# Four-layer gated cross-attention stack: layer 1's feed-forward routing is begun inside layer 1's attention

## The chip, the cores and the metric

The kernel runs on one core of a Trainium2 chip, as one launch. The metric is the device time of that launch in microseconds (us), lower is better. Five engines work side by side and meet only at semaphores: PE (TensorE: matmuls and transposes; PEld is its weight load), DVE (VectorE), ACT (ScalarE), POOL (GpSimd) and SP (SyncE, which here only starts DMAs). Each engine runs its own instructions strictly in the order in which the program lists them; an instruction that waits for a semaphore holds up all that stand behind it on that engine.

## The reference

`x` has 16 batches of 256 tokens of 128 features, 4096 tokens, all float32. Four layers follow one another; each adds tanh(gate) times a cross-attention on 64 context tokens per batch, and then tanh(gate) times a feed-forward. The change is about layer 1:

```python
x = x + jnp.tanh(g_xattn[1]) * _L1_xattn_ref(ctx, ctx, _layernorm(x), mask, ...)   # 16 heads of 8
x = x + jnp.tanh(g_ffn[1]) * _L1_ffn_ref(_layernorm(x), proj, C1, Win1, Wout1, C2, Win2, Wout2)
# _L1_ffn_ref, x normalised again already:
a = entmax15(layernorm_noaffine(x @ proj))      # routing: 16 logits a token, their entmax
h = gelu(((([x, 1] @ Win1) * (a @ C1)) @ Wout1.T))      # 128 -> 64 -> 512
y = (([h, 1] @ Win2) * (a @ C2)) @ Wout2.T              # 512 -> 64 -> 128
```

`entmax15` sorts the 16 logits of a token, forms running sums of them and of their squares, takes a square root for each of the 16 places, finds from these the threshold and squares what stands above it. All the tokens are independent of each other in it.

## The kernel before, in words

The 4096 tokens stand on the 128 partitions as 32 tiles of 128 tokens (`NT = 32`). The feed-forward goes in 8 groups of 4 tiles (`NG = 8`, `TPG = 4`, `GW = 512` tokens). The layers run one after another; the engines' orders are written out by hand.

**Layer 1's attention** has 16 turns, one for each batch of two tiles. In the steady turn b PE does `maxima_transposes(b)`, `natural(b+1, 0)`, `shift(b)`, `output_tokens(b-1)`, `to_features(b+2)`, `values(b+1)`, `natural(b+1, 1)`, `weighted(b)`, `turned(b+1)`. DVE does `split(b)`, `added(b-2)` (the residual, L1982, and its `bn_stats`, L1896), `maxima(b+1, 0)` (L1946), `output(b-1)`, `values(b+1)`, `maxima(b+1, 1)`. ACT does two exponentials (L1297), an evacuation of features, one of outputs (L1302) and one of maxima. POOL normalises the two tiles of a later batch (L1608); after its last batch it does `similarity_rows()` (L1686 to L1691) for layer 2.

**The front of layer 1's feed-forward** comes when that attention is over: `ln_statistics(2)` on DVE and ACT for all 32 tiles, then, group by group, the normalised tiles (`norms`, DVE for groups 0 to 2, POOL L1641 for the rest), their transposes (`features`, PE L838), the evacuation to `xnT_all`, the logits (`logits`, PE L850) and their evacuation to `lg`. Entmax is done in four quarters of 8 tiles by the class `Entmax` on DVE: `variances()` (L2235 to L2243), `sorted()` (L2248 to L2254), `deltas()` (L2260 to L2270), then ACT's root (`delta_roots(q)`, L1398, another function table than Gelu), then `thresholds()` (L2276 to L2282). POOL's `squares(q)` and `gates(g)` (L1648 to L1657) make the gates of a group from it; `gates(g)` writes the one buffer `a4`. DVE does quarters 0 and 1 nearly whole before the turns of the feed-forward begin.

**A turn g of the feed-forward** on PE is, in this order: `hidden(g, 0)` (L873), `outputs(g-1)` (L888), `gate_transposes(g+1)` (L826, waits for `a4` of group g+1), `hidden(g, 1)`, `rank1(g+1)` (L855), `gates(g+1)` (L864), and the two halves of `rank2(g)` (L879). ACT evacuates both gate products and does four Gelus (L1403). DVE's `rank1(g)` (L2295) makes `z1s`, for which `hidden(g, 0)` waits; `rank2(g)` (L2300) makes `z2s`, for which `outputs(g)` waits; `output(g)` adds the residual (L1889) and takes the statistics (L1896). Between these DVE has the quarters 2 and 3. The order on DVE decides when each is late: `quarter[2].deltas()` stands between `rank2(0)` and `output(0)`, its `thresholds()` after `rank2(1)`, for gates that PE transposes in turn 3; quarter 3 is two turns further on, for gates of turn 5. ACT has `delta_roots(2)` behind turn 1 and `delta_roots(3)` behind turn 3. In turn 7 PE also transposes the first group of layer 2 (`features_s(0)`, L940), which POOL normalises (L1704) as soon as DVE has the statistics of the first 20 tiles (`better_root(settled)`, L1878 to L1880, ending in `stats_ready`).

Of the kernel before, what the change touches and what calls it, by code (L numbers as in the profile page):

```python
# [34 lines left out]
def flamingo_stack(nc, A, out):  # L35
# [22 lines left out]
    with ctx:  # L58
# [119 lines left out]
        F2S = {"xn": 3, "xT": NG, "xT_evac": NG, "lg": NG, "lg_evac": NG}  # L178
# [4 lines left out]
        T3, F3S = NG, {"xn": NG + 3, "xT": 2 * NG, "xT_evac": 2 * NG, "lg": 2 * NG}  # L183
# [96 lines left out]
        qT = vals[:, 4:8, :].rearrange("p (n a) d -> p n (a d)", n=2)  # L280
        SETTLED, MASKED_FIRST, FIRST_NORMED, FIRST_SIMILAR = NT - TPG, 6, 3 * TPG, 5 * TPG
# [8 lines left out]
        hT = scratch(big_a, 8192, 128, 4, GW)  # L290

# [84 lines left out]
        def _(pe):  # L376
# [118 lines left out]
            def narrow_attention(L, s, G, down2=None):  # L495
# [183 lines left out]

                def layer1():  # L680
# [6 lines left out]
                    for b in range(B):  # L687
                        maxima_transposes(b)
                        if b + 1 < B:
                            natural(b + 1, 0)  # L690
                        shift(b)
                        if b:
                            output_tokens(b - 1)
                        if b + 2 < B:
                            to_features(b + 2)
                        if b + 1 < B:
                            values(b + 1)
                            natural(b + 1, 1)
                        weighted(b)
                        if b + 1 < B:  # L700
                            turned(b + 1)
# [117 lines left out]
            def mumoe(features_s, similarities):  # L819
# [9 lines left out]
                def features(g):  # L829
                    if g in (0, 1, 2):  # L830
                        pe.wait_ge(front_sems.xn, g + 1)
                    else:
                        pe.wait_ge(r_xn, g - 2)
                    if g > 1:
                        pe.wait_ge(front_sems.xT_evac, g - 1)
                    at = 4 + g % 2 if g < NG - 1 else 7
                    for j in range(TPG):
                        mm = nc.tensor.transpose(bank[at][:, j * 128:(j + 1) * 128], xn[:, g % 2, j], ident[:, :])  # L838
                    mm.then_inc(front_sems.xT, 1)

                def logits(g):
                    pe.wait_ge(front_sems.xT_evac, g + 1)
                    if g > 1:
                        pe.wait_ge(front_sems.lg_evac, g - 1)
                    at = 6 + g % 2 if g < NG - 1 else 6
                    if g == NG - 1:
                        pe.wait_ge(front_sems.lg_evac, g)
                    for j in range(TPG):
                        t = TPG * g + j
                        mm = nc.tensor.matmul(bank[at][:, j * E1:(j + 1) * E1], xnT_all[:, t * 128:(t + 1) * 128], proj1,  # L850
                                              start=True, stop=True)
                    mm.then_inc(front_sems.lg, 1)
# [30 lines left out]
                def outputs(g, first=False):  # L883
                    pe.wait_ge(r_z2s, g + 1)
                    if not first:
# [6 lines left out]
                def turn(g, first=False, second=False, last=False):  # L892
                    pe.wait_ge(r_z1s, g + 1)
                    hidden(g, 0)
                    if first:
                        features(NG - 1)
                    else:
                        outputs(g - 1, first=second)
                    if not last:
# [4 lines left out]
                    if first:  # L904
                        logits(NG - 1)
                    if not last:
                        rank1(g + 1)
                        gates(g + 1)
                    if first:
                        pe.wait_ge(front_sems.lg_evac, NG)  # L910
                    rank2(g, 0)
                    if last:
# [4 lines left out]

                features(0)
                features(1)
                for g in range(NG - 1):  # L920
                    logits(g)
                    if g + 2 < NG - 1:
                        features(g + 2)
                pe.wait_ge(front_sems.xT_evac, NG - 1)
                gate_transposes(0)
                rank1(0)
                gates(0, first=True)
                turn(0, first=True)
                turn(1, second=True)
                with pe.Fori(2, NG - 1) as g:  # L930
                    turn(g)
                turn(NG - 1, last=True)
# [249 lines left out]
            pe.wait_ge(layer_done, 3)  # L1182
# [12 lines left out]
        def _(act):  # L1195
# [81 lines left out]
            def narrow_attention(L, s, scale):  # L1277
# [48 lines left out]
                if wide:  # L1326
                    act.wait_ge(e.down, NC2 * NG)
                for b in range(B):
                    exponentials(b)
                    if b + 2 < B:  # L1330
                        feature_evac(b + 2)
                    output_evac(b)
                    if wide and b + 2 < B:
# [42 lines left out]
            def mumoe(first_similar):  # L1376
# [8 lines left out]
                def feature_evac(g):  # L1385
                    act.wait_ge(front_sems.xT, g + 1)
                    nc.scalar.copy(xnT_all[:, g * GW:(g + 1) * GW], bank[4 + g % 2 if g < NG - 1 else 7][:, :]) \
                        .then_inc(front_sems.xT_evac, 1)

                def logit_evac(g):  # L1390
                    act.wait_ge(front_sems.lg, g + 1)
                    nc.scalar.copy(lg[:, TPG * g:TPG * g + TPG, 0:E1], bank[6 + g % 2 if g < NG - 1 else 6][:, 0:TPG * E1]
                                   .rearrange("p (j e) -> p j e", j=TPG)).then_inc(front_sems.lg_evac, 1)
# [6 lines left out]
                def turn(g, first=False, last=False):  # L1400
                    for c in range(4):
                        act.wait_ge(r_h, 2 * g + c // 2 + 1)
                        nc.scalar.activation(hT[:, c], bank[4 + c % 2][:, :], ACT.Gelu).then_inc(r_h_evac, 1)  # L1403
                        if c == 1:
# [1335 lines left out]
```

## Time and profile before

| | |
|---|---|
| time, median of 3 runs (lowest, highest) | 1220.93 us (1217.3, 1223.5) |
| profiled execution: time / span | 1220.49 us / 1218.5 us |
| busy: PE, PEld | 1052.1 us (86%), 641.8 us (53%) |
| busy: DVE, ACT, POOL | 767.3 us (63%), 473.2 us (39%), 359.9 us (30%) |
| mean granted TensorE clock | 0.908 of full |
| attention of layer 1 | from about 351 to 479 us of the span |
| front of its feed-forward, to the first `z1s` | 479.8 to 511.7 us |
| its eight turns, to the last `z2s` | 512.5 to 577.9 us |

The profile gives for one execution the busy time of each engine, the timeline of each instruction, and before it how long the engine stood idle and what ended that. A busy share is an average over the stages of four layers; which engine sets the pace has to be read for each stage from the timeline and from the chain of waits, which runs back from the last instruction to what released each. Matmuls of float32 are listed in two passes, so that four tiles show as eight.

### The profile page before, as it was taken

The page shows a single profiled execution, that of the slowest core. Times are in us where ns is not written, and L with a number is a line of the kernel's source. Part 1 is how long each engine was busy: PE and PEld are TensorE (multiplying, and loading weights), DVE is VectorE, ACT ScalarE, POOL GpSimd, SP SyncE. Part 2 cuts the span into 40 slices and gives each one's busy share as a digit, 9 for nine tenths or more (in the row PEclk, how much of TensorE's full clock was granted, in tenths as well). Part 3 has the DMA queues.
Part 4 walks back from the last instruction along what each step waited for, and adds up shares of the span by engine and source line. Part 5 has one row for each costly group of instructions (what it writes and reads, how often), then busy time and mean ns, then how long its engine had stood idle before and what let it go on. Part 6 is the DMA issues. An engine that isn't in the chain of part 4 may idle for free.

```text
span 1218.5 us, 17829 instructions
## 1 busy us (share of the span) xinstructions
PE 1052.1 (86%) x6290; PEld 641.8 (53%) x6290; DVE 767.3 (63%) x2233; ACT 473.2 (39%) x905; POOL 359.9 (30%) x399
## 2 busy tenths in 40 slices
PE   6989999988779996899898899999999997099980
PEld 5336666655544443634676555666645554067660
DVE  1757777768867666775577445555667777544334
ACT  1445656551014443355223333333244443065533
POOL 0050000001162254602244221200332675536661
PEclk9989999996569998599799899999999998599995
DMA  7082000012000002000001443334100011321116
GB/s 183 11 302 86 1 1 1 1 33 55 0 1 1 2 1 81 31 0 0 1 1 33 96 84 70 71 72 101 39 1 10 28 35 37 120 113 34 34 43 217
DMA packets 36164, 61.91 MB, mean 51 GB/s; under 512 B 5969, under 2 KB 20408, under 8 KB 34994
## 3 DMA queue, kind: packets, MB, share of 16 engines
q1 hardware_dynamic: 31474, 52.33, 15.9%
q0 software_dynamic: 4608, 8.50, 2.1%
q8 instruction: 49, 0.80, 0.3%
q14 instruction: 33, 0.27, 0.1%
HBM read 40.40 MB, written 21.45 MB: 51 GB/s over the span
## 4 chain that ended last, share of the span: by engine, by line
PE 60%; issue 16%; DVE 12%; ACT 4%; DMA 4%; POOL 3%; SPq 0%; DVEq 0%; POOLq 0%; ACTq 0%
PE bank L1147 6%; PE bank L534 6%; PE bank L412 5%; PE bank L455 5%; PE bank L1088 3%; PE bank L1158 3%; PE bank L597 2%; PE bank L441 2%; PE bank L448 2%; DVE nmax L1946 2%; PE bank L1104 2%; DMA big_a<-gates 2%; PE bank L392 2%; ACT att L1297 2%; PE bank L553 1%
## 5 line engine op out<-in xcount | busy, mean ns | idle before, releaser
L1088 PE MATMUL bank<-big_b 128*128 128x512 f32 x288 | 139.3, 608 | 0.0
L1946 DVE TENSOR_REDUCE nmax<-bank 128x16 f32<-128x1024 f32 x64 | 78.4, 1225 | 55.5 <-PE bank L540 36.6
L1608 POOL TENSOR_SCALAR xn<-xw,mean,rstd 128x128 f32<-128x128 f32 x64 | 51.3, 810 | 184.0 <-PE bank L515 90.5
L1495 ACT ACTIVATE att<-bank 128x512 f32<-128x512 f32 (+1 forms) x72 | 43.0, 597 | 146.4 <-PE bank L1088 146.0
L1776 POOL DMA_INDIRECT expert_outs<-big_a,big_b x80 | 77.9, 973 | 58.3 <-DVE big_a L2619 35.6
L1104 PEld LDWEIGHTS bank<-big_b,att 128*128 128x128 f32 (+1 forms) x576 | 74.0, 194 | 36.2 <-issue 19.2
L2491 DVE TENSOR_TENSOR att<-att,bank 128x512 f32<-128x512 f32 (+1 forms) x72 | 49.3, 684 | 61.1 <-PE bank L1104 58.4
L1104 PE MATMUL bank<-big_b,att 128*128 128x128 f32 (+1 forms) x576 | 79.3, 281 | 7.7 <-DVE xw L1889 4.6
L1889 DVE SCALAR_TENSOR_TENSOR xw<-bank,tg,xw 128x128 f32<-128x128 f32 (+3 forms) x80 | 43.0, 537 | 58.2 <-PE bank L455 47.1
L1763 POOL DMA_INDIRECT expert_rows<-xw,big_b x64 | 63.5, 993 | 53.2 <-DVEq L2044 36.3
L1297 ACT ACTIVATE att<-bank 128x1024 f32<-128x1024 f32 x64 | 62.0, 1021 | 40.8 <-PE bank L576 40.8
L1147 PE MATMUL bank<-big_b 128*128 128x512 f32 (+1 forms) x192 | 74.9, 534 | 0.7 <-ACT big_b L1522 0.7
L1088 PEld LDWEIGHTS bank<-big_b 128*128 128x128 f32 x288 | 50.6, 196 | 37.9 <-issue 37.1
L455 PE MATMUL bank<-vals,att 128*128 128x128 f32 x512 | 69.9, 280 | 0.2 <-ACT att L1249 0.2
L412 PE MATMUL bank<-big_a,xnT 128*128 128x512 f32 x128 | 67.4, 631 | 0.5 <-ACT xnT L1234 0.5
L2613 DVE TENSOR_TENSOR big_b<-big_b,bank 128x512 f32<-128x512 f32 (+1 forms) x48 | 28.7, 599 | 58.0 <-ACT big_b L1529 58.0
L455 PEld LDWEIGHTS bank<-vals,att 128*128 128x128 f32 x512 | 62.2, 192 | 4.5 <-issue 3.6
L2502 DVE TENSOR_TENSOR att<-att,big_a 128x512 f32<-128x512 f32 x64 | 44.6, 698 | 29.8 <-DMA big_a<-gates 29.8
L1249 ACT COPY att<-bank 128x512 f32<-128x512 f32 x64 | 36.0, 589 | 55.0 <-PE bank L448 55.0
L1676 POOL MEMSET big_a<- 128x96 f32 x1 | 0.2, 179 | 188.9 <-DVEq L2662 188.9
L1896 DVE BATCH_NORM_STATS2 stats<-xw 128x6 f32<-128x128 f32 (+1 forms) x224 | 52.4, 283 | 2.5
L1715 POOL TENSOR_SCALAR xn<-xw,mean,rstd 128x128 f32<-128x128 f32 x32 | 25.2, 803 | 97.4 <-PE bank L1066 62.5
(409 smaller groups left out, 2219.7 us busy)
## 6 DMA issues: line engine op xcount, KB each, us to landing
big_a<-gates SPq DMA_DIRECT2D x14, 1024.0 KB, 10.0
expert_rows<-big_b SPq DMA_DIRECT2D x1, 5240.0 KB, 20.1
expert_outs<-big_b SPq DMA_DIRECT2D x1, 4096.0 KB, 32.5
big_a<-expert_outs SPq DMA_DIRECT2D x6, 512.0 KB, 8.1
big_a<-expert_rows SPq DMA_DIRECT2D x1, 2620.0 KB, 15.1
xw<-in_x SPq DMA_DIRECT2D x1, 2048.0 KB, 10.9
big_a<-in_mask SPq DMA_DIRECT2D x2, 1024.0 KB, 12.4
big_b<-in_w_in SPq DMA_DIRECT2D x1, 2048.0 KB, 8.0
```

Source lines behind the costliest of these rows:

```text
L412: return nc.tensor.matmul(bank[2 * j + h][:, :], xnT[:, 0, j * 128:(j + 1) * 128], G[:, b, h * 512:(h + 1) * 512], start=True, stop=j > 0)
L455: mm = nc.tensor.matmul(bank[7 - 3 * j][:, 0:128], probsT[:, j, k * 128:(k + 1) * 128], vals[:, k], start=(k == 0), stop=(k == 7))
L534: mm = nc.tensor.matmul(bank[4 + g], feat(b)[rows_g, j * 128:(j + 1) * 128], G[rows_g, b, :], start=True, stop=wide)
L1088: mm = nc.tensor.matmul(bank[2 * (n % 3) + k][:, :], w13[:, k, c * 128:(c + 1) * 128], xnT_all[:, g * GW:(g + 1) * GW], start=True, stop=True)
L1104: mm = nc.tensor.matmul(bank[6][:, j * 128:(j + 1) * 128], act2[0:w, n % LAG, j * 128:(j + 1) * 128], w2T[0:w, c], start=(c == 0 and j == ...
L1147: mm = nc.tensor.matmul(bank[1 + 2 * r + k][:, 0:n * 128], w_in3[:, ex, c:c + 128], xsT[:, q % 2, 0:n * 128], start=True, stop=True)
L1297: nc.scalar.activation(pT[:, 2 * half:2 * half + 2].rearrange("p i c s -> p (i c s)"), psum[:, 1024 * half:1024 * (half + 1)], ACT.Exp, sc ...
L1608: ins = nc.gpsimd.tensor_scalar(xn[:, b % 2, j], x[:, t], mean[:, t:t + 1], rstd[:, t:t + 1], SUB, MUL)
L1763: nc.gpsimd.indirect_dma_start(rows3, bass.IndirectOffsetOnAxis(slots3[:, k, t:t + 1].bitcast(u32), 0), xw[:, t, :], None, bounds_check=NE ...
L1776: nc.gpsimd.indirect_dma_start(outs3, bass.IndirectOffsetOnAxis(numbers3[:, ex, i:i + 1].bitcast(u32), 0), xs[:, ex, i, 0:D], None, bounds ...
L1896: nc.vector.bn_stats(stats[:, ds(t + j, 1), :].rearrange("p a k -> p (a k)"), x[:, ds(t + j, 1), :].rearrange("p a d -> p (a d)"))
L1946: nc.vector.tensor_reduce(nmax[:, j], psum[:, 2048:3072].rearrange("p (h t) -> p h t", t=T), AX.X, MAX, negate=True).then_inc(s.free, 1)
```

## The change

Nothing of the arithmetic of a tile is changed, except that the statistics of layer 1's second normalisation come from VectorE alone (a first guess by an integer operation and three steps of refinement, `first_root` and `better_root`, as other layers have it) and for 8 tiles at a time, in place of `ln_statistics(2)` with ACT's root for all 32.

- **Inside the attention.** DVE gets the statistics of tiles 0 to 7 in turns 5 and 6, of tiles 8 to 15 in turns 9 and 10, and quarter 0's entmax up to the radicand in turns 11 to 14, cut into pieces and put ahead of the two `maxima`. POOL normalises the 16 tiles into a buffer of their own (`xq`) after its batches 10 and 14. PE transposes them by twos in turns 7, 8, 11 and 12, and makes 8 tiles' logits in turn 9 and 8 in turn 13; ACT evacuates both. POOL does `similarity_rows` in three parts after its batches 6, 7 and 8.
- **Behind the last turn.** ACT has `delta_roots(0)` right behind the last output; DVE has `thresholds()` of quarter 0 ahead of the last `output`.
- **In the feed-forward.** The front is gone. PE has the features and logits of groups 4 and 5 in turns 0 and 1, of 6 and 7 in turns 2 and 3. They share bank 7 with `outputs`, so `features(6)` waits for `output(1)` on DVE and `features(7)` for `output(2)`. DVE has quarter 1 between `rank1(0)` and `rank2(1)`, quarter 2 from `rank1(2)` to `rank2(3)`, quarter 3 from `rank1(4)` to `rank2(5)`. ACT has `delta_roots(1)` in turn 1, `delta_roots(2)` at the end of turn 2 and `delta_roots(3)` at the end of turn 4. In turn 1 PE transposes the gates of group 2 at the end, in the other turns at the old place.

```diff
 # PE, layer 1's attention (ACT has the same pattern: wait, then copy)
+                def early_features(n):
+                    pe.wait_ge(r_xn, 2 * n + 2)
+                    if n:
+                        pe.wait_ge(front_sems.xT_evac, n)
...
+                    for j in range(2):
+                        mm = nc.tensor.transpose(bank[6][:, S + j * 128:S + (j + 1) * 128], xq[:, 2 * n + j], ident[:, :])
+                def early_logits(q):
+                    pe.wait_ge(front_sems.xT_evac, QT // 2 * (q + 1))
+                    for j in range(QT):
+                        t = QT * q + j
+                        mm = nc.tensor.matmul(bank[6][:, S + j * E1:S + (j + 1) * E1], xnT_all[:, t * 128:(t + 1) * 128],
+                                              proj1, start=True, stop=True)
...
                         if b + 2 < B:
                             to_features(b + 2)
+                        early(b, 0)
                         if b + 1 < B:
                             values(b + 1)
                             natural(b + 1, 1)
                         weighted(b)
+                        early(b, 1)
 # PE, feed-forward
+                def second_turn():
+                    pe.wait_ge(r_z1s, 2)
+                    hidden(1, 0)
+                    features(5)
+                    hidden(1, 1)
+                    outputs(0)
+                    logits(5)
+                    rank2(1, 0)
+                    rank2(1, 1).then_inc(r_z2, 1)
+                    pe.wait_ge(front_sems.lg_evac, 3)
+                    next_gates(2)
+                def turn(g):
                     pe.wait_ge(r_z1s, g + 1)
                     hidden(g, 0)
+                    outputs(g - 1)
+                    if g + 1 < NG:
                         gate_transposes(g + 1)
                     else:
                         features_s(0)
                     hidden(g, 1)
+                    if g in (2, 3):
+                        features(g + 4)
+                    if g + 1 < NG:
                         rank1(g + 1)
                         gates(g + 1)
+                    if g in (2, 3):
+                        logits(g + 4)
+                        pe.wait_ge(front_sems.lg_evac, g + 2)
                     rank2(g, 0)
...
 # ACT, feed-forward
+                def turn(g):
+                    gelus(g, 0)
+                    second_gates(g)
...
+                    gelus(g, 1)
+                    if g in (2, 3):
+                        feature_evac(g + 4)
+                    if g + 1 < NG:
                         rank_gates(g + 1, 0)
+                    if g in (2, 3):
+                        logit_evac((g + 4,), bank[6], g + 2)
+                    if g in (2, 4):
+                        delta_roots(g // 2 + 1)
 # POOL, feed-forward
                 squares(0)
                 gates(0)
+                pool.wait_ge(stats_ready, 5)
+                norms(4)
                 gates(1)
+                norms(5)
+                squares(1)
+                gates(2)
+                gates(3)
+                pool.wait_ge(stats_ready, 6)
+                norms(6)
+                norms(7)
+                for q in range(2, 4):
                     squares(q)
                     gates(2 * q)
                     gates(2 * q + 1)
 # DVE, feed-forward
+                rank1(0)
+                quarter[1].moments()
                 quarter[1].variances()
                 quarter[1].sorted()
+                rank1(1)
+                rank2(0)
                 quarter[1].deltas()
+                output(0)
                 quarter[1].thresholds()
+                rank2(1)
+                moments_of(last_quarter)
+                first_root(last_quarter)
+                for _ in range(3):
+                    better_root(last_quarter)
+                nc.vector.drain().then_inc(stats_ready, 1)
+                rank1(2)
+                quarter[2].moments()
                 quarter[2].variances()
                 quarter[2].sorted()
+                output(1)
+                rank1(3)
+                rank2(2)
                 quarter[2].deltas()
+                output(2)
                 quarter[2].thresholds()
+                rank2(3)
+                rank1(4)
...
+                output(3)
+                rank1(5)
+                rank2(4)
                 quarter[3].deltas()
+                output(4)
                 quarter[3].thresholds()
+                rank2(5)
+                rank1(6)
+                output(5)
+                step(nc.vector.drain())
+                moments_of(settled)
+                first_root(settled)
+                rank1(7)
+                rank2(6)
+                for _ in range(3):
+                    better_root(settled)
+                nc.vector.drain().then_inc(stats_ready, 1)
```

## Rows read from the trace of the kernel before

**Rows 1.** Busy by stretch, three turns: start:end, length, PE, PEld, DVE, ACT, POOL, PEclk, DMA.

```profile
530.39:538.95 8.56, 7.77 (x37) 3.05 (x35) 7.88 (x56) 5.43 (x10) 1.74 (x4) 1.00 0.00 1
538.95:547.80 8.85, 7.68 (x34) 3.04 (x34) 7.52 (x22) 5.00 (x8) 0.54 (x1) 1.00 0.00 0
...
563.37:571.00 7.63, 7.63 (x37) 3.04 (x35) 4.78 (x17) 3.77 (x7) 2.96 (x4) 1.00 0.00 0
```

**Rows 2.** Timeline, the attention's last output: start, length, engine, line, operation.

```profile
476.66 1.28 ACT L1554 ACT_TABLE_LOAD   x1
...
479.78 0.20 ACT L1554 ACTIVATE warm<-ones 1x1 f32<-1x1 f32 x1 [1.83 <-DVEq L2667]
```

**Rows 3.** Timeline, from the first quarter's threshold to its first gating.

```profile
503.75 0.17 DVE L2282 TENSOR_TENSOR big_a<-big_a 128x8 f32<-128x8 f32 x1
...
506.15 1.09 PE L826 MATMUL bank<-ident,big_a 128*128 128x128 f32 x4 [1.61 <-POOL big_a L1657]
...
511.70 0.75 DVE L2295 SCALAR_TENSOR_TENSOR big_a<-bank,colb,big_a 128x512 f32<-128x512 f32 x1 [1.29 <-ACT big_a L1383]
```

**Rows 4.** Timeline, an undisturbed attention turn.

```profile
420.84 1.22 DVE L1946 TENSOR_REDUCE nmax<-bank 128x16 f32<-128x1024 f32 x1 [1.53 <-PE bank L540]
...
421.55 0.38 PE L515 MATMUL bank<-ident,xn 128*128 128x128 f32 x2
...
422.26 0.44 PE L586 MATMUL bank<-wblk,ctxT 128*64 128x128 f32 x4 [0.33 <-ACT att L1297]
...
424.01 1.23 DVE L1946 TENSOR_REDUCE nmax<-bank 128x16 f32<-128x1024 f32 x1 [0.81 <-PE bank L540]
```

**Rows 5.** Timeline, an attention turn beside GpSimd's two-tensor operation.

```profile
453.49 2.12 POOL L1691 TENSOR_TENSOR big_a<-big_a 32x1024 f32<-32x1024 f32 x1
...
454.42 1.23 DVE L1953 CAST msplit<-nmax 128x32 bf16<-128x32 f32 x1
```

**Rows 6.** Timeline, VectorE: pieces of a quarter's routing and of an output.

```profile
523.56 0.28 DVE L2260 TENSOR_TENSOR big_a<-big_a 128x128 f32<-128x128 f32 x1
...
526.83 0.23 DVE L2270 TENSOR_SCALAR big_a<-big_a 128x128 f32<-128x128 f32 x1
...
531.18 0.28 DVE L2276 TENSOR_TENSOR big_a<-big_a 128x128 f32<-128x128 f32 x1
...
533.21 0.70 DVE L2235 BATCH_NORM_STATS2 big_a<-lg 128x6 f32<-128x16 f32 x8
...
538.14 0.75 DVE L2295 SCALAR_TENSOR_TENSOR big_a<-bank,colb,big_a 128x512 f32<-128x512 f32 x1
...
551.39 0.87 DVE L1896 BATCH_NORM_STATS2 stats<-xw 128x6 f32<-128x128 f32 x4
```

**Rows 7.** Timeline, PE: a turn's four gate transposes.

```profile
565.43 0.60 PE L826 MATMUL bank<-ident,big_a 128*128 128x128 f32 x4
```

**Rows 8.** Timeline, PE: a group's logits, inside the first turn.

```profile
517.90 1.07 PE L850 MATMUL bank<-big_b 128*128 128x16 f32 x8
```

**Rows 9.** Timeline, end of the feed-forward.

```profile
564.16 0.17 DVE L1878 TENSOR_TENSOR lnt<-rstd 128x20 f32<-128x20 f32 x1
...
568.04 6.34 POOL L1704 TENSOR_SCALAR xn<-xw,mean,rstd 128x128 f32<-128x128 f32 x8 [9.16 <-DVEq L2347]
...
573.05 0.60 PE L940 MATMUL bank<-ident,xn 128*128 128x128 f32 x4
...
577.93 0.75 DVE L2300 SCALAR_TENSOR_TENSOR big_a<-bank,colb,big_a 128x512 f32<-128x512 f32 x1 [3.01 <-PE bank L879]
```

**Rows 10.** Timeline, ScalarE: a switch of its table and the root.

```profile
546.66 1.28 ACT L1398 ACT_TABLE_LOAD   x1
547.95 0.31 ACT L1398 ACTIVATE big_a<-big_a 128x128 f32<-128x128 f32 x1
```

**Rows 11.** Busy time by stretch around changes of the granted clock (PEclk).

```profile
516.00:518.00 2.00, 2.00 (x8) 0.69 (x6) 1.86 (x21) 1.14 (x3) 0.47 (x2) 0.67 0.00 0
...
586.00:590.00 4.00, 4.00 (x12) 1.63 (x12) 0.76 (x2) 0.69 (x1) 0.00 (x0) 0.50 0.00 0
```

More of the change, by code:

```diff
@@ L890, in outputs, with next_gates, first_turn @@
                     mm.then_inc(r_o, 1)
-                def turn(g, first=False, second=False, last=False):
+                def next_gates(g):
+                    gate_transposes(g)
+                    rank1(g)
+                    gates(g)
+                def first_turn():
+                    pe.wait_ge(r_z1s, 1)
+                    hidden(0, 0)
+                    gate_transposes(1)
+                    hidden(0, 1)
+                    features(4)
+                    rank1(1)
+                    gates(1)
+                    rank2(0, 0)
+                    rank2(0, 1).then_inc(r_z2, 1)
+                    logits(4)
+                def second_turn():
[10 more added lines that the diff above has]
+                def turn(g):
                     pe.wait_ge(r_z1s, g + 1)
                     hidden(g, 0)
[L895 to L899, printed above, removed]
+                    outputs(g - 1)
+                    if g + 1 < NG:
                         gate_transposes(g + 1)
@@ L916, in turn @@
                     rank2(g, 1).then_inc(r_z2, 1)
[L918 to L924, printed above, removed]
+                rank1(0)
                 gate_transposes(0)
-                rank1(0)
                 gates(0, first=True)
-                turn(0, first=True)
-                turn(1, second=True)
-                with pe.Fori(2, NG - 1) as g:
+                first_turn()
+                second_turn()
+                for g in range(2, NG):
                     turn(g)
-                turn(NG - 1, last=True)
                 outputs(NG - 1)
@@ L1427, in mumoe @@
+                delta_roots(0)
+                nc.scalar.activation(warm[:, 2:3], ones[0:1, 0:1], ACT.Gelu)
                 gate_evac(0)
                 rank_gates(0, 0)
-                delta_roots(1)
-                turn(0, first=True)
-                turn(1)
-                delta_roots(2)
-                turn(2)
-                turn(3)
-                delta_roots(3)
-                for g in range(4, NG):
-                    turn(g, last=g == NG - 1)
+                first_turn()
+                second_turn()
@@ L1439, in layer3_keys @@
+                for g in range(2, NG):
+                    turn(g)
             def layer3_keys(n):
@@ L1790, in _ @@
             attention_norms(1, narrow)
-            similarity_rows()
-            pool.wait_ge(layer_done, 3)
             mumoe()
@@ L2058, in layer1 @@
                     maxima(0, 1)
+                    q0, q1, q2 = (slice(QT * q, QT * q + QT) for q in range(3))
                     for b in range(B):
@@ L2304, in output @@
                     residual(3, TPG * g, bank[7][:, :], r_o_read, g + 1, tiles=TPG)
[L2306 to L2313 removed]
+                settled, last_quarter = slice(0, FIRST_SIMILAR), slice(3 * QT, NT)
@@ L2355, in mumoe @@
+                rank1(6)
+                output(5)
+                step(nc.vector.drain())
+                moments_of(settled)
+                first_root(settled)
+                rank1(7)
+                rank2(6)
+                for _ in range(3):
+                    better_root(settled)
+                nc.vector.drain().then_inc(stats_ready, 1)
+                step(tensor_scalar(y[:, 0], ident[:, :], -1.0 / D, None, ADD))
+                output(6)
+                rank2(7)
                 return output
```

384 lines of the change are left out of this document (232 added, 152 removed).

## The prediction

> **What bounds the kernel now.** I read the timeline of all engines from 410 to 585 us first, then the busy time cut into the turns of the feed-forward, then the idle times ahead of single instructions. Three stretches count.
>
> In the attention of layer 1 PE sets the pace: a turn lasts 424.01 − 416.73 = 7.3 us, and in it PE stands still only 0.33 us, ahead of `values`, for an exponential. DVE has two gaps in a turn, 1.53 us ahead of the first `maxima` and 0.81 us ahead of the second [rows 4].
>
> Behind the attention, the first threshold of a quarter is out at 503.75 + 0.17 = 503.9, and the first `z1s` starts at 511.70 [rows 3]. The reader is to see that from ACT's table load at 476.66 [rows 2] to there 35 us go by that no turn of the feed-forward covers. This is what the change can win.
>
> In the turns PE is the bound where nothing else interferes: 7.63 us, all of it busy. Turns 2 and 3, which hold routing work of DVE, take 8.56 and 8.85 us, with DVE busy 7.88 and 7.52 us [rows 1]. So DVE has little room there already, and a piece of routing that PE needs in the same turn can't hide.
>
> **Gain at the front.** After the last output ACT loads the root's table, 1.28 us, and takes the root, 0.31 us [rows 2, 10]: the root is out at 476.66 + 1.6 = 478.3. That the load itself does not wait shows in [rows 2]: it ran at once, and the activation behind it stood 1.83 us for DVE. The thresholds take 533.21 − 531.18 = 2.0 us, with the wake-up 2.1 [rows 6], so they are out at 480.4. From there to `z1s` it was 511.70 − 503.9 = 7.8 us; `rank1(0)` now goes ahead of the transposes, which takes some 0.9 off: 6.9. `z1s(0)` starts at 487.3, a gain of 24.4 us. GpSimd's `squares` and `gates` are in these 6.9, 506.15 − 503.9 = 2.2 us [rows 3].
>
> **Cost in the attention.** PE gets eight pairs of transposes, 0.38 us a pair [rows 4], and twice 8 tiles of logits. A group of 4 took 1.07 us, the last pass overlapping, so 8 take 1.8 [rows 8]. Four pairs and both logits stand just ahead of `values`, where 0.33 us is free. Sum: 4 × 0.05 + 4 × 0.35 + 2 × (1.8 − 0.3) = 4.6; I take 4.4, since one semaphore of two is passed without a halt. DVE's pieces are at most 1.7 us in the first gap and 1.0 in the second (four of the ten operations of `deltas`, 3.5 us for ten [rows 6]; two scans). The gaps are 1.53 and 0.81, PE asks for the result only some 0.5 us later, and turns with early work on PE are longer: nothing. Without this cover all the pieces would be on the path, some 10 us of quarter 0 and 4 of statistics. ACT's copies fall in its idle time. GpSimd's `similarity_rows` moves from turns 13 to 15 to turns 2 to 5; beside its two-tensor operation a cast of DVE took 1.23 us [rows 5] and PE waited. What it cost there moves along; I take nothing, and as bounds one such cast more or less, ±1.2. The 6.4 us in which it normalises 8 tiles (0.79 each, [rows 9]) is free between its batches; nothing on PE waits, as the first pair is due a turn later.
>
> The Trainium skill, "SBUF — State Buffer", section "SBUF: two separate sides", makes the port that VectorE and GpSimd share an exclusive lock for a whole instruction. The long cast fits it. By that rule the two blocks of early normalising could hold DVE's `split` in two turns as well, which would be some 1 to 2 us more than my sum; no row here has such a normalising under a cast.
>
> **Cost in the turns.** H(g) is the start of `hidden(g, 0)`. Steady prices: hidden 1.06, four transposes 0.60 [rows 7], 0.53 with the overlap off, rank1 1.05, gates 1.06, logits 0.9, and rank2 as what remains, 1.87. From the end of a turn's hidden work to H everything is in PE's order.
>
> *Turn 0* keeps its 10.3 us (512.45 to 522.77): the features, logits and gates it has are of the same number.
>
> *Turn 1:* the gates of group 2 need quarter 1's thresholds. Hidden, features, hidden, outputs, logits and their evacuation bring ACT to H + 5.8; table and root 1.6: 7.4; thresholds 2.1: 9.5; GpSimd 2.2: 11.75; transposes, rank1, gates 2.7; evacuation and `z1s` 1.75: 16.2. Before it was 7.6: +8.6. PE stands still about 4.4 us.
>
> *Turn 2:* `features(6)` waits for `output(1)`, which is behind quarter 2's moments to sort, 538.14 − 533.21 = 4.9 us [rows 6], and its own multiply-add of 0.75. PE goes on at 5.6; features, rank1, gates, logits, evacuation and rank2 give 11.4: +2.8.
>
> *Turn 3:* this is the place that decides. `deltas` of quarter 2 is behind `rank2(2)`, which waits for the end of PE's turn 2. So from H: `z2s` 0.8, `deltas` 3.5 (523.56 to 527.06), `output(2)` 0.75 + 0.87 = 1.6, `thresholds` 2.1 [rows 6], GpSimd 2.2: the gates are there at 10.2, where PE wants them at 2.1. Then transposes 0.5, hidden 1.06, features 0.5, rank1 1.05, gates 1.06, logits with evacuation 1.2, rank2 1.87, `z2s` and `z1s` one behind the other 1.85: 19.4. Before 8.85 [rows 1]: +10.6. ACT is caught too: its root stands ahead of the Gelus of turn 3, but both come to less than this chain.
>
> *Turn 4* has no wait: 7.6, −0.35. *Turn 5* is turn 3 without features and logits: 17.6, +10.0. *Turn 6:* nothing.
>
> *Turn 7:* layer 2's statistics are now out after three refinements behind `rank2(6)`: 0.8 + 3 × 0.63 (nine operations of 0.17 with their gaps, [rows 9]) = 2.7; four tiles of GpSimd 3.2: 5.9; then as before from 573.05 to 577.93, 4.9 [rows 9]: 10.9 from H instead of 6.9: +4.0.
>
> Sum of the turns: 8.6 + 2.8 + 10.6 − 0.35 + 10.0 + 4.0 = 35.7.
>
> **The clock.** It fell from its upper level (2.4 GHz) to the lower (1.2) after PE's half-idle turns of layer 2, 0.50 at 586 to 590; in turn 0 it was on the way back up at 516 to 518, some 4.5 us after PE was kept busy [rows 11]. Turn 3's gap of about 2 us left it at 1.00 [rows 1]. The stalls here are 4.4, 8, 8 and 4 us. At half clock four transposes take 1.09 [rows 3] instead of 0.60 [rows 7]; if the first 4.5 us behind a stall go at half clock, transposes, hidden, features and part of rank1 lose 2.4 us. Bounds: nothing, and four times twice that, 19. I take it whole behind the two long stalls and by half behind the others: 7.
>
> **Sum.** Against the profiled execution, 1220.5 us (its span 1218.5, and 2 around it), which is 0.4 from the median: 1220.5 − 24.4 + 4.4 + 35.7 + 7 = 1243. All behind the feed-forward is shifted as it is.
>
> **Rivals.**
> *A, faster: the routing hides.* If DVE and ACT did the quarters in their idle time and PE's turns kept their length but for the features and logits moved in (4 × 1.4), it would be 1220.5 − 24.4 + 4.4 + 5.6 = 1206. For it: DVE idles 2.8 us of a late turn [rows 1]. Against: DVE's order, `rank2(2)` ahead of `deltas`, `thresholds` ahead of `rank2(3)`. It decides from the point at which the turns grow by less than 20 us in all. 0.13.
> *B, a draw:* turns 3 and 5 lose half of what I say, because a wait that I chain is met earlier, and the clock stays up: 1220.5 − 20 + 25.5 = 1226, or a little less. 0.10.
> *C, worse: DVE's pieces are not covered in the attention* and come on the path with their 14 us, or the clock stays down through each stall's next turn: 1243 + 14 = 1257, or 1236 + 19 = 1255 and more. For it: at 586 to 590 PE was busy throughout, 4.00 of 4 us, and the level stayed low [rows 11]. 0.15.
> *The forecast,* order costs turns 3 and 5 ten microseconds each: 0.62, its own range 1232 to 1254.
>
> **Chances.** A measurement tells about 0.5% from no change, 1214.8 to 1227.0. Faster 0.13 (A); same 0.09 (most of B); slower 0.78 (the rest). Range 1223 to 1259: it leaves out A, some of B and the end of C.
>
> **What would show it.** First `z1s` near 492 (487.3 + 4.4) in the span. H(3) to H(4) and H(5) to H(6) of 17 to 20 us, with PE idle ahead of L826's transposes by about 8 us and GpSimd as what ends it. H(4) to H(5) near 7.6. PEclk at 0.5 behind these. If the two odd turns are near 9 us, the prediction is wrong in its main step; if the attention grows by over 8 us, in its second.

## The result and the profile after

The changed kernel took 1243.2 us (median of 9 runs, 1237.6 to 1251.1), the kernel before beside it 1221.6 (10 runs, 1216.7 to 1225.9): ratio 1.0176, 95% interval 1.0147 to 1.0204. It is slower. The profiled execution took 1240.06 us, 19.6 more than the 1220.49 of before; mean granted clock 0.907 against 0.908. A turn is counted here as in the prediction, from H(g), the start of `hidden(g, 0)`, to the next. The two traces, laid side by side, give this balance:

| stretch | before | after | difference | forecast |
|---|---|---|---|---|
| first `shift` of layer 1's attention, its place in the span | 362.44 | 364.70 | +2.3 | 0 |
| attention, first `shift` to last | 109.96 | 116.82 | +6.9 | +4.4 |
| from there to H(0) | 40.11 | 15.12 | −25.0 | −24.4 |
| H(0) to `z2s(7)`, eight turns | 65.42 | 110.49 | +45.1 | +35.7 and 7 of the clock |
| `z2s(7)` to the end of the span | 640.5 | 631.1 | −9.4 | 0 |

The sum is +19.8, the difference of the spans. Two terms stand in it that the forecast had smaller or at nothing: 9.1 us in and ahead of the attention instead of 4.4, and 9.4 us given back later.

The turns of the changed kernel, busy time by stretch from H(1) to `z2s(7)` (columns as in [rows 1]), and ahead of them a row of the front:

```profile
485.50:491.60 6.10, 2.82 (x6) 1.25 (x6) 4.26 (x16) 3.34 (x5) 1.73 (x4) 0.72 0.00 0
...
507.70:525.27 17.57, 10.94 (x48) 4.66 (x47) 11.11 (x43) 7.07 (x12) 5.79 (x10) 0.85 0.00 1
525.27:536.95 11.68, 11.38 (x47) 5.78 (x47) 7.06 (x52) 6.17 (x11) 2.65 (x4) 0.79 0.00 1
536.95:557.56 20.61, 11.10 (x48) 5.25 (x47) 8.59 (x27) 6.10 (x11) 2.14 (x5) 0.83 0.00 1
557.56:565.18 7.62, 7.62 (x34) 3.04 (x34) 6.76 (x52) 4.91 (x8) 0.00 (x0) 1.00 0.00 1
565.18:586.88 21.70, 12.50 (x37) 4.26 (x35) 8.53 (x25) 5.55 (x10) 2.13 (x5) 0.69 0.00 0
586.88:594.50 7.62, 7.62 (x34) 3.04 (x35) 3.85 (x14) 3.77 (x7) 0.00 (x0) 1.00 0.00 0
594.50:607.13 12.63, 8.69 (x39) 3.78 (x37) 4.13 (x16) 4.72 (x8) 6.34 (x8) 0.86 0.01 2
```

The last five rows are turns 3 to 7. In the kernel before turn 3 took 8.85 us [rows 1] and turn 5 took 7.62. What PE and DVE waited for, from the timeline:

```profile
519.38 0.63 PE L871 MATMUL bank<-ident,big_a 128*128 128x128 f32 x4 [4.48 <-POOL big_a L1767]
546.87 1.12 PE L871 MATMUL bank<-ident,big_a 128*128 128x128 f32 x4 [7.70 <-POOL big_a L1767]
556.10 0.75 DVE L2493 SCALAR_TENSOR_TENSOR big_a<-bank,colb,big_a 128x512 f32<-128x512 f32 x1 [11.36 <-PE bank L924]
575.08 1.11 PE L871 MATMUL bank<-ident,big_a 128*128 128x128 f32 x4 [7.68 <-POOL big_a L1767]
600.62 0.66 PE L1007 MATMUL bank<-ident,xn 128*128 128x128 f32 x4 [3.90 <-POOL xn L1830]
```

The number in brackets is the idle time ahead of the instruction, and behind the arrow stands what ended it. PE stood 4.5, 7.7, 7.7 and 3.9 us; the forecast had 4.4, 8, 8 and 4. Then DVE stands 11.4 us until PE has done its turn: the two wait for one another in a ring. Behind the two long stalls the transposes take 1.12 and 1.11 us instead of 0.60 [rows 7], which is the clock at its lower level; behind the two short ones they take 0.63 and 0.66, and the clock is low only after them (0.50 from 520 to 528, 0.60 from 602 to 606).

The front went as worked out. The root is again right behind the load, the threshold behind the root, and `z1s(0)` at 495.84:

```profile
485.78 1.28 ACT L1490 ACT_TABLE_LOAD   x1
487.07 0.31 ACT L1490 ACTIVATE big_a<-big_a 128x128 f32<-128x128 f32 x1
487.42 0.29 DVE L2476 TENSOR_TENSOR big_a<-big_a 128x128 f32<-128x128 f32 x1 [1.50 <-ACT big_a L1490]
...
495.84 0.75 DVE L2488 SCALAR_TENSOR_TENSOR big_a<-bank,colb,big_a 128x512 f32<-128x512 f32 x1 [2.78 <-ACT big_a L1475]
```

### The profile page after: what moved, and what is told of

Read it like the earlier page. It is cut to its first block, busy times and chain, and to the rows that moved or that the text cites. A ratio compares the mean times of both kernels' runs of the same rounds, so it can differ in the third digit from the quotient of the medians.

```text
span 1238.2 us, 17883 instructions
## 1 busy us (share of the span) xinstructions
PE 1055.2 (85%) x6290; PEld 636.4 (51%) x6290; DVE 773.1 (62%) x2278; ACT 475.5 (38%) x907; POOL 368.7 (30%) x411
## 3 DMA queue, kind: packets, MB, share of 16 engines
q1 hardware_dynamic: 31474, 52.33, 15.7%
## 4 chain that ended last, share of the span: by engine, by line
PE 62%; issue 15%; DVE 12%; ACT 4%; POOL 3%; DMA 3%; SPq 0%; DVEq 0%; POOLq 0%; ACTq 0%
PE bank L1214 6%; PE bank L540 5%; PE bank L418 5%; PE bank L461 5%; PE bank L1155 4%; PE bank L1225 3%; PE bank L1171 2%; PE bank L398 2%; PE bank L603 2%; PE bank L447 2%; PE bank L454 2%; DVE nmax L2070 2%; PE bank L918 2%; ACT att L1363 1%; PE bank L559 1%
## 6 DMA issues: line engine op xcount, KB each, us to landing
big_a<-expert_rows SPq DMA_DIRECT2D x1, 2620.0 KB, 15.7
xw<-in_x SPq DMA_DIRECT2D x1, 2048.0 KB, 11.1
big_a<-in_mask SPq DMA_DIRECT2D x2, 1024.0 KB, 12.1
```

## Experiments

Theory: the turns grow because DVE's list puts a quarter's `deltas` and `thresholds` behind work that waits for PE, and PE's list puts the gates' transposes ahead of everything that it could do meanwhile; the clock adds to it. Rivals: the stalls cost mostly through the clock; or the routing is simply too much work for the turns.

**One: order on DVE, for quarters 2 and 3.**

```diff
 output(1)
-rank1(3)
-rank2(2)
 quarter[2].deltas()
-output(2)
+rank1(3)
+rank2(2)
 quarter[2].thresholds()
+output(2)
...
```

> Against the changed kernel (1243 us): the same work, only DVE's order differs in four turns. deltas of quarters 2 and 3 go ahead of rank1(3) and rank1(5), their thresholds ahead of output(2) and output(4). Theory (order): the routing that PE needs in turns 3 and 5 was started only when the turn before had ended on PE. Turn 3 goes from 20.6 to about 15 us, turn 4 from 7.6 to 11 (z1s(5) now behind deltas), turn 5 from 21.7 to 10.5: some 13 less, 1229 us. Rival (load): DVE simply has too much work in these turns, in whatever order: turns 3 to 5 keep their 50 us, 1243 us. Rival (table): ACT's root and its two table loads ahead of the Gelus set the end, not DVE: a gain of at most 4 us, 1239.

Measured: 1230.4 us, ratio 1.0107 (1.0048 to 1.0166). Turns 3, 4, 5: 14.0, 10.5, 14.3 us, together 11.2 less than after. Not one instruction fewer, only their order: this confirms what makes turns 3 and 5 long, and that the amount of work does not. Turn 5 stayed 3.8 above the expectation; its granted clock was 0.66, so some of the 11.2 us can be the clock's.

**Two: the rows back behind GpSimd's last batch.** `similarity_rows` as in the kernel before, the rest of the change kept.

> Against the changed kernel: similarity_rows goes back behind POOL's last batch, all three parts together; nothing else. Theory: in turn 5 of the attention its two-tensor operations met DVE's new statistics of quarter 0 and made that turn 11.0 instead of 7.3 us; without the meeting the turn is 7.3 again, and the rows cost 1 to 2 us in turns 13 to 15 as in the kernel before. Net 2 to 3 us less: 1240 to 1241. Rival: the turn is long because of DVE's own added work ahead of the maxima, wherever the rows are: that turn stays above 10 us and the time is 1244 or more.

Measured: 1242.3 us, ratio 1.0183 (1.0138 to 1.0228). Attention turn 5, which is 10.92 us in the changed kernel, is 7.29 again, and turns 3 and 6 (7.34 and 7.77) are 7.29 too; but turns 12 to 14 are 9.06, 10.85 and 7.61 instead of 7.66, 8.58 and 6.54. That is 4.7 us, where 1 to 2 were expected. The loss moved to where the rows are, and nothing was won.

**Three: PE kept busy in the stalls**, with 4, 7 and 7 matmuls of 128x512 (0.89 us each at the full clock) that nobody reads, ahead of the transposes of groups 2, 4 and 6.

> Against the changed kernel: PE gets products that nobody reads in its three long stalls (4, 7 and 7 of 128x512, about 1.06 us each at full clock, into bank 3, ahead of the gate transposes of groups 2, 4 and 6). Theory: the clock fell because PE stood still, and the work behind each stall went at half clock for some microseconds; kept busy, PEclk stays at 1.00 from turn 1 on and turns 1 to 5 get 5 to 8 us shorter in all: 1236 to 1238. Rival: the fall costs nothing on the path, because DVE or ACT end each piece anyway: within 1 us of 1243. Rival: the products come too late or run over the stall and cost more than they give: 1245 or more.

Measured: 1238.7 us, ratio 1.0170 (1.0113 to 1.0226). In its trace turns 1 to 5 are 15.7, 13.0, 18.9, 7.6 and 17.1 us, 6.9 less than after. Behind the long stalls PEclk was 0.50 in the changed kernel:

```profile
546.00:550.00 4.00, 3.13 (x9) 1.30 (x10) 0.00 (x0) 0.58 (x1) 1.14 (x3) 0.50 0.00 0
574.00:578.00 4.00, 2.92 (x8) 1.22 (x8) 0.00 (x0) 0.58 (x1) 1.27 (x4) 0.50 0.00 0
```

With the unread matmuls it is 1.00 in turns 3 and 5, while a slice of turn 2 is still low:

```profile
528.00:532.00 4.00, 3.70 (x12) 1.00 (x11) 0.75 (x1) 1.55 (x3) 0.00 (x0) 0.63 0.01 2
...
540.00:544.00 4.00, 2.51 (x14) 1.13 (x13) 0.00 (x0) 0.87 (x2) 2.04 (x5) 1.00 0.01 4
544.00:548.00 4.00, 3.70 (x21) 1.80 (x21) 0.00 (x0) 2.07 (x5) 0.00 (x0) 1.00 0.00 0
```

So the clock's share of these turns is 6.9 us or a little more in this pair of traces, near the forecast's 7. The runs do not show it: the median moved by 4.5, and the ratio to the kernel before, run beside each, from 1.0176 to 1.0170 only.

**Four: quarter 1 ahead as well.** As one, with `quarter[1].deltas()` ahead of `rank1(1)`, its thresholds ahead of `output(0)`, ACT's root at the end of turn 0.

> e1 and the same for quarter 1: deltas ahead of rank1(1), thresholds ahead of output(0), and ACT's delta_roots(1) at the end of turn 0 instead of behind turn 1's logits. Theory: quarter 1's gates are ready before PE ends rank2(1), so turn 1 goes from 17.6 to about 11.5 us, a further 6 less than e1: 1223 us. Rival (load): DVE's work in turns 0 to 2 is only moved, turn 1 shorter but turn 2 longer by as much: equal to e1. Rival: the table loads in turn 0 delay Gelus and make turn 1 start later by 2.6 us, gaining only 3.

Measured: 1235.2 us, ratio 1.0124 (1.0077 to 1.0172): a miss. Turn 1 did fall, from 17.6 to 12.5 us, but turns 3 and 5 are 16.7 and 16.6 us, where the first experiment had 14.0 and 14.3. All eight turns together are 99.7 us, and 100.3 in the first experiment. The intervals of the two overlap, and of the 5.9 us between the spans of the two traces 4.5 stand ahead of the attention; so this kernel is neither shown to be slower than the first experiment's nor to have won anything on it. In turn 3 PE waited ahead of its transposes for 2.80 us in both kernels. What differs is the clock. Turn 3 of this kernel, and then of the first experiment's:

```profile
538.00:542.00 4.00, 2.74 (x8) 1.22 (x8) 0.70 (x4) 0.58 (x1) 1.44 (x4) 0.55 0.00 0
542.00:546.00 4.00, 4.00 (x12) 1.59 (x10) 0.00 (x0) 1.62 (x3) 0.00 (x0) 0.60 0.02 4
```

```profile
541.00:545.00 4.00, 2.88 (x14) 1.41 (x14) 0.56 (x3) 1.70 (x4) 1.30 (x4) 1.00 0.00 0
545.00:549.00 4.00, 3.70 (x21) 1.75 (x20) 0.00 (x0) 1.24 (x3) 0.00 (x0) 1.00 0.01 4
```

The same wait at the same place found the clock at 0.55 in one and at 1.00 in the other. A shorter stall in one turn does not add up with the rest as long as other stalls stay.

**Five: every piece by its due time.** `deltas` and `thresholds` as in four; the last quarter's statistics split around `rank1(0)`; the moments of quarters 2 and 3 a piece earlier; quarter 3's `deltas` in two halves around `rank1(5)`; layer 2's statistics refined ahead of `rank1(7)`; GpSimd's last normalised tiles ahead of the gates of groups 2 and 3. And on PE and ACT, in turns 3 and 5:

```diff
 hidden(g, 0)
 outputs(g - 1)
-gate_transposes(g + 1)
 hidden(g, 1)
...
 rank1(g + 1)
+gate_transposes(g + 1)
 gates(g + 1)
```

> The changed kernel with every piece of the routing ordered by when it is due: entmax differences of quarters 1 to 3 ahead of rank1 of the turn in which they are wanted, thresholds ahead of output, statistics of the last quarter finished before quarter 1's entmax so that the last normalised tiles come earlier, the gates' transposes of turns 3 and 5 moved on PE behind rank1, logits(7) and its eviction with them, and the statistics for layer 2 refined ahead of rank1(7). Theory (the order on VectorE and PE's head-of-queue waits make the long turns): turns of about 11, 11, 9, 10, 8, 10.5, 7.6 and 8 us, z2s(7) about 571 to 577, so 20 to 30 us less than the changed kernel between its first hidden matmul and z2s(7), and 1210 to 1218 in all. Rival (the clock takes back what the order gives, as in the run with all four quarters ahead): where the waits go the PE slices at half clock come in other turns, z2s(7) stays at 585 or later and the time at 1222 or above.

Measured: 1212.3 us, ratio 0.9945 (0.9920 to 0.9971): faster than before. H(0) to `z2s(7)` is 80.5 us instead of 110.5. The trace shows no wait over 1.6 us ahead of a hidden or transposing matmul in the turns. `z2s(7)` comes at 582.4 and not at 571 to 577 as expected: in this trace the attention begins at 366.7 and lasts 120.0 us, and turn 5 takes 12.1.

**Six: five, with the rows one attention turn earlier.**

> The same kernel as the one before it, with GpSimd's three parts of the similarity rows one attention turn earlier (behind batches 5, 6, 7 instead of 6, 7, 8). In the changed kernel attention turn 5 is 10.9 us instead of 7.3, beside the third part. Theory A (VectorE's statistics of the first half are held while GpSimd's two-input operations of the third part run: 1.98, 0.92 and 0.89 us where 0.2 to 0.5 is usual): the statistics stay where they are and meet no two-input operation of GpSimd, turn 5 is 7.3 to 8.3, no other turn grows by over 1, attention is 2.5 to 3.5 shorter. Theory B (GpSimd itself is late: its third part with its normalisation is 11.9 us of work in a turn of 7.3): the long turn of about 10.9 moves to turn 4 and attention is no shorter.

Measured: 1210.5 us, ratio 0.9932 (0.9905 to 0.9958). Neither theory as put: turn 5 is 7.28, and a turn of 10.67 stands two turns earlier, in turn 3, not one. In it the statistics of another slice are refined, and an operation of 0.16 us lasts as long as GpSimd's:

```profile
383.78 2.12 POOL L1827 TENSOR_TENSOR big_a<-big_a 32x1024 f32<-32x1024 f32 x1
383.95 1.98 DVE L2014 SCALAR_TENSOR_TENSOR lnt<-lnt 128x4 f32<-128x4 f32 x1
```

Its turns sum to 77.5 us.

**Seven and eight: the clock behind `z2s(7)`.** What the changed kernel wins back lies first between `z2s(7)` and the similarity matmul of turn 2 in layer 2: 602.88 − 577.93 = 24.95 us before, 625.96 − 607.13 = 18.83 after. The kernel before runs there at a clock of 0.50 [rows 11], the changed one does not. So matmuls that nobody reads go into the kernel before, in two gaps of PE behind `z2s(7)`: first 8 and 4 of them, then 2 and 1.

> The kernel before, with 8 and 4 matmuls of 128x512 whose output nobody reads put into TensorE's first two gaps after z2s(7) (581 to 583 and 584 to 585 us), the rest unchanged. Theory A (the 6 to 8 us that the changed kernel wins back behind z2s(7) are the clock's: in the kernel before, 586 to 600 us ran at a granted clock of 0.50 and the first similarity matmul of turn 1 stood at 597.0): the clock stays at 1.00 there, that matmul comes 4 to 6 us sooner, the run 2 to 5 us shorter. Theory B (they are won by waits that had been met early, not by the clock): the matmul stays within 1 us of 597 and the time is the same or up to 1.5 us longer.

> The kernel before, with 2 and 1 matmuls of 128x512 whose output nobody reads in TensorE's gaps behind z2s(7). In the run with 8 and 4 of them each took 0.89 us (7.11 us for 8), so 10.7 us were put where 2.8 were idle; there the granted clock stayed at 1.00, but the added work hid what that is worth. From z2s(7) to the first similarity matmul of turn 2 the kernel before took 24.95 us with 12 us at a clock of 0.50, the changed kernel 18.8 at 1.00, the run with 8 and 4 26.2 (18.8 and the 7.9 that did not fit, within 0.5). Theory A (the clock alone makes the 6 us): the stretch is 18.8 to 20.5 us, the run 4 to 6 us shorter than before. Theory B (the clock falls all the same, as 2.7 us of matmuls change little of what TensorE does, or it falls later instead): the stretch stays at 24 or more, or the time within 1.5 us of before.

Measured: with 8 and 4, 1224.5 us, ratio 1.0039 (1.0018 to 1.0061). I had sized them at a quarter of what they take: 7.11 us for the eight, against gaps of 1.8 and 0.9. It decides nothing but that the clock can be held. With 2 and 1, 1217.9 us, ratio 0.9964 (0.9942 to 0.9986), which is 4.4 us less. Before (the matmul that ends the stretch), and then with 2 and 1:

```profile
602.88 1.10 PE L949 MATMUL bank<-big_a,xnT 128*128 128x64 f32 x8
```

```profile
586.00:590.00 4.00, 3.90 (x17) 1.95 (x16) 1.87 (x7) 2.12 (x6) 0.00 (x0) 1.00 0.00 0
590.00:594.00 4.00, 4.00 (x26) 2.35 (x24) 1.12 (x4) 0.69 (x1) 1.16 (x2) 1.00 0.00 0
...
601.20 1.10 PE L954 MATMUL bank<-big_a,xnT 128*128 128x64 f32 x8
```

With `z2s(7)` at 582.37 the stretch is 18.83 us, the changed kernel's to the hundredth. So 6.1 of the 9.4 us given back are the clock: a slice at 0.50 that the kernel before has behind `z2s(7)`, and that the changed kernel had already had in its turns (0.60 at 602 to 606) and did not have again. The other 3.3 us come later, and no step has to explain them: from the matmul shown to the end of the span it is 615.6 us in the kernel before and 612.3 in the changed one, and from 611.5 to 617.3 in the traces of all the kernels here, whose code is the same from there on.

**Nine: five, with the rows in four pieces** of some 5 us behind batches 5 to 8, away from every statistic.

> The kernel with everything ordered by when it is due, with GpSimd's similarity rows cut into four pieces of about 5 us behind batches 5 to 8, so that its two-input operations lie at about 389 to 400 us, where VectorE has no statistics to do (they lie at 384 to 389 and from 400.7 on). With the rows one turn earlier the long attention turn moved from turn 5 (10.9 to 11.5) to turn 3 (10.7), where a VectorE operation of the settling roots took 1.98 us beside a two-input operation of GpSimd from 383.8 to 385.9. Theory A (the meeting of the two engines makes the long turn, wherever): no attention turn but those with the routing's pieces is over 8 us, attention is 3 to 4 us shorter than 116.0, the whole 2 to 4 shorter than with the rows a turn earlier. Theory B (GpSimd's total work makes it): a turn of 10 to 11 remains.

Measured: 1214.4 us, ratio 0.9931 (0.9906 to 0.9957). No turn of 10.7 is left there, but turns 3 and 4 are 8.72 and 8.95: 3.1 us together, where it was 3.4; the time is that of six (ratio 0.9932). The attention is 117.4 us where theory A had 112 to 113; 1.6 of that is one logits turn of 10.22 for 8.59. Theory A missed in that it took only the statistics for what a meeting can hold. The next kernel's trace shows what is held now, the split of the maxima, which PE waits for in every turn:

```profile
396.01 2.12 POOL L1840 TENSOR_TENSOR big_a<-big_a 32x1024 f32<-32x1024 f32 x1
396.41 1.77 DVE L2105 CAST msplit<-nmax 128x32 bf16<-128x32 f32 x1
398.20 1.03 POOL L1836 CAST big_a<-big_a 32x1024 bf16<-32x1024 f32 x1
398.21 1.07 DVE L2106 TENSOR_TENSOR msplit<-nmax,msplit 128x32 bf16<-128x32 f32 x1
```

**Ten: nine, with 2 and 1 unread matmuls**, run on two chips.

> The kernel above with 2 and 1 unread matmuls in TensorE's gaps behind z2s(7). In the two runs with the pieces ordered by their due time the stretch from z2s(7) to the similarity matmul of turn 2 was 22.0 and 25.0 us, at a clock of 0.50 again for 12 us, where the changed kernel had 18.8. Theory A (clock): 19 to 20.5 us, and 3 to 6 us less in all. Theory B: no change, within 1.5 us.

> The last kernel once more, for the comparison on one chip: attention turns 3 and 4 of 8.7 and 8.9 us, 0.991 to 0.995 of before.

Measured: 1211.9 us, ratio 0.9930 (0.9899 to 0.9960), and 1208.6 us, ratio 0.9894 (0.9865 to 0.9923). The stretch behind `z2s(7)` is 18.8 us against 22.0 in nine and 25.0 in six, as the clock's theory had it; the times of nine and ten overlap and do not show it. It is 0.7 and 1.1% under the kernel before, and 0.9894 is the lowest ratio measured here; the intervals of five, six, nine, ten and eleven overlap.

**Eleven: ten, with the rows in layer 1's quantised feed-forward.**

> The last kernel (routing by due time, 2 and 1 unread matmuls behind z2s(7)) with GpSimd's similarity rows taken out of the attention: six pieces of one or two operations behind its rescaling of tile groups 1 to 6 of layer 1's quantised feed-forward, where GpSimd worked 1.05 us of each 8.7. In the attention a move of the pieces only moved the loss: 3.6 us in turn 5, 3.4 in turn 3, or 1.4 and 1.7 in turns 3 and 4, each time with VectorE operations that read and write SBUF only (0.18 us otherwise) lasting until GpSimd's two-input operation or cast ended (1.77 and 1.07 us at 396.4 and 398.2). Theory A (whatever VectorE's chain has to do there is held, so only a stretch in which VectorE is not the one waited for is free): attention turns 3 and 4 are 7.3, attention 3.1 shorter, the feed-forward at most 1 us longer, 2 to 3 us less in all. Theory B (VectorE's quantisation chain is waited for in that feed-forward as well): its turns of 8.7 grow by 1 to 2 us each in those with a two-input piece, 3 to 6 in all, and nothing is won.

Measured: 1209.9 us, ratio 0.9918 (0.9891 to 0.9945), no gain over ten on the same chip. Attention turns 3 and 4 are 7.28 each, as theory A says; but the feed-forward's turns are longer, 9.6 us behind a scaling piece and 10.3 behind a two-input piece, where 8.7 to 9.1 is usual, as theory B says. Over the last five turns that is 5.8 us more, against 3.1 won in the attention:

```profile
297.86 1.05 POOL L1754 TENSOR_TENSOR xn<-xn,qsc 128x512 f32<-128x512 f32 x1 [5.75 <-DVE xn L2374]
...
307.44 1.05 POOL L1754 TENSOR_TENSOR xn<-xn,qsc 128x512 f32<-128x512 f32 x1 [4.51 <-DVE xn L2374]
...
317.77 1.05 POOL L1754 TENSOR_TENSOR xn<-xn,qsc 128x512 f32<-128x512 f32 x1 [6.00 <-DVE xn L2374]
```

## Why the prediction held in its sum, and where its steps missed

The time came out within 0.3 us of 1243, and that is partly luck: terms missed by 2.3, 2.5, −0.6, 2.4 and −9.4 us, in the order of the table, about −2.9 together, which is the miss for the profiled execution. Of the signs that were to show it, PE's waits of 8 us, turn 4 and PEclk came as said, but the first `z1s` came at 495.8 and not near 492, and turns 3 and 5 took 20.6 and 21.7 us, outside the 17 to 20.

*The front* was right: 25.0 for 24.4 us, by the steps named.

*The attention* was mis-sized: 6.9 for 4.4 us. PE's early work cost a little less than was worked out: the four turns with two pairs are 0.37 longer each and the two with the logits 1.29, 4.1 in all for 4.4. The failed step is "I take nothing, and as bounds ±1.2" for the moved `similarity_rows`. They cost 1.4 us in the kernel before (turns of 8.42 and 7.56 for 7.29) and 4.2 after: 3.6 in turn 5 and 0.5 in turns 3 and 6, which experiment two puts down to them as well. That is 2.8 more. In turn 5:

```profile
402.72 2.12 POOL L1816 TENSOR_TENSOR big_a<-big_a 32x1024 f32<-32x1024 f32 x1
404.91 1.03 POOL L1814 CAST big_a<-big_a 32x1024 bf16<-32x1024 f32 x1
405.04 0.92 DVE L1995 SCALAR_TENSOR_TENSOR lnt<-lnt 128x8 f32<-128x8 f32 x1
406.02 2.13 POOL L1816 TENSOR_TENSOR big_a<-big_a 32x1024 f32<-32x1024 f32 x1
406.20 1.98 DVE L1997 TENSOR_SCALAR rstd<-lnt 128x8 int32<-128x8 int32 x1
408.21 1.22 DVE L2070 TENSOR_REDUCE nmax<-bank 128x16 f32<-128x1024 f32 x1
```

The next maxima, for which PE stood ready, start when GpSimd's subtraction ends. The row that warned was there [rows 5]; I took its price from one cast, not from all that DVE has to do in the 11 us of the third part. Of the 9.1 us in and ahead of the attention, the other 2.3 are its later start. It lies at 362.4, 367.6 and 365.6 in three traces whose code is the same up to there, so no step explains it, and none is needed. The attention itself varies as well: with the same code it took 115.7 to 120.0 us in five traces, so a term of 1 us is not shown by one of them.

On the early normalising, the mild reading was right in its price. Beside the first block a cast and a subtraction of DVE took 0.18 and 0.19 us, as alone; beside the second they were held, but for parts of a microsecond, and that turn took 7.29 us, no more than an undisturbed one:

```profile
415.90 2.64 POOL L1792 TENSOR_SCALAR big_a<-xw,mean,rstd 128x128 f32<-128x128 f32 x3
417.15 0.18 DVE L2077 CAST msplit<-nmax 128x32 bf16<-128x32 f32 x1
417.36 0.19 DVE L2078 TENSOR_TENSOR msplit<-nmax,msplit 128x32 bf16<-128x32 f32 x1
...
447.03 3.13 POOL L1792 TENSOR_SCALAR big_a<-xw,mean,rstd 128x128 f32<-128x128 f32 x4 [0.37 <-DVEq L2236]
448.33 0.32 DVE L2077 CAST msplit<-nmax 128x32 bf16<-128x32 f32 x1
448.68 0.40 DVE L2078 TENSOR_TENSOR msplit<-nmax,msplit 128x32 bf16<-128x32 f32 x1
```

The kernel before had such a meeting too, which the prediction says no row has: at 360.20 the cast took 0.26 us and the subtraction 0.41 beside GpSimd's normalising.

The rule of the Trainium skill, "SBUF — State Buffer", section "SBUF: two separate sides", that the shared port is locked for the whole instruction, fits GpSimd's two-input operations and casts, where DVE's cast ended with GpSimd's operation (398.18 beside 398.13, in the rows under experiment nine). For the normalising the rows contradict it: the subtraction of 0.40 us, from 448.68 to 449.08, lies inside one normalising instruction, from 448.59 to 449.39, and ended 0.31 us ahead of it.

*The turns.* With the clock in them, forecast and measured: turn 1 16.2 and 17.6, turn 2 11.4 and 11.7, turn 3 19.4 and 20.6, turn 4 7.6 and 7.6, turn 5 17.6 and 21.7, turn 6 as before (7.6), turn 7 10.9 and 12.6, and turn 0 10.3 and 11.1. The forecast's are without the 7 us for the clock; 45.1 for 42.7 in all. The mechanism of each is seen in the waits above, and experiment one shows it for turns 3 and 5, where the order alone is worth 11 us. Experiment three puts the clock at 6.9 or a little more, in one pair of traces. In turn 3 of the kernel before, where the clock stayed at 1.00, PE stood 1.2 us (8.85 less 7.68 busy, [rows 1]) and not about 2.

*Behind the feed-forward* stands the step that failed most: "all behind the feed-forward is shifted as it is". It missed by 9.4 us, of which 6.1 are the clock, by experiment eight, and 3.3 lie within what that stretch varies. [rows 11] showed the slice at 0.50 in the kernel before; I used it to price the stalls and did not ask whether it would still be there.

*The rivals.* The routing's hiding (A) is not excluded by its amount: with another order the same work in the same turns gives 1210 to 1212 us, near its 1206. It was excluded by the order alone, which is what the forecast said against it.

## What to carry to other kernels

When work is moved beside a pipelined loop, write each engine's list by due time before asking whether the engine has room: here the order alone decided between 1.8% slower (the changed kernel) and 0.6% faster (experiment five). Price a moved operation by everything that the other engine has to do in its new place, not by one row of its old place. And a stall changes where the clock is low afterwards: ask of every slow slice behind the change whether it stays.

## What the runs showed of the hardware

- Beside GpSimd's TENSOR_TENSOR and CAST from SBUF to SBUF, casts and small elementwise operations of DVE that touch only SBUF end with GpSimd's: 1.77 and 1.07 us for 0.18 and 0.19, and 1.98 for 0.16. DVE's `BATCH_NORM_STATS2` from SBUF keeps its 0.28 to 0.29 us beside the TENSOR_TENSOR (at 464.7 in the kernel before), and its reduction and copies out of PSUM keep theirs (1.23 and 0.45 us). Beside GpSimd's normalising the cast took 0.18 to 0.34 us and the subtraction 0.19 to 0.41, over all the traces here.
- Two unread matmuls and one, 2.98 us of PE, kept the granted clock at 1.00 for the 12 us that followed, and were worth 6.1 us there.
- After one and the same wait of 2.80 us the clock was 0.55 in one kernel and 1.00 in another, whose turns ahead of it were different.
